# Attention slots with their matmuls grouped by tile shape, and the scores evicted by ScalarE

### What does this kernel compute?

```python
def _L0_attn_ref(x, ...):             # x: 64 x 133 x 64, h = 8 heads of hd = 8
    qkv = (x @ w_qkv.T + b_qkv).reshape(b, n, 3, h, hd).transpose(2, 0, 3, 1, 4)
    q, k, v = (qkv[0], qkv[1], qkv[2])
    qgr, _ = jnp.linalg.qr(q)
    kgr, _ = jnp.linalg.qr(k)
    attn_grass = jnp.einsum('bhnd,bhmd->bhnm', qgr, kgr) ** 2 * grassman_scale
    dots = jnp.einsum('bhnd,bhmd->bhnm', q, k)
    attn_eucl = dots * scale
    attn_riem = dots ** 2 * riem_scale
    a = jnp.concatenate([attn_eucl, attn_riem, attn_grass], axis=1)
    ...                                # batch norm of the 24 maps
    a = jnp.einsum('oc,bcnm->bonm', conv_w, a) + conv_b[None, :, None, None]
    a = jax.nn.softmax(a, axis=-1)
    out = jnp.einsum('bhnm,bhmd->bhnd', a, v)
    out = out.transpose(0, 2, 1, 3).reshape(b, n, c)
    return out @ w_proj.T + b_proj

h = _L0_tok_ref(x, ...)                # 5 image tokens of 64 for each of 64 samples
h = jnp.concatenate([h, _L0_txt_ref(x_txt, ...)], axis=1)   # and 128 text tokens
h = h + _L0_attn_ref(_layernorm(h, axis=-1), ...)
h = h + _L0_ffn_ref(_layernorm(h, axis=-1), ...)            # shared expert and top 2 of 8
```

### What does the change do?

The PE's slot is put in another order, so that matmuls of one tile shape follow each other: the linear part of a run is taken out of `mixed` and stands beside the dots, the two halves of `mixed` are joined, and the q/k projections, the product with the values, the transposes and the projection are moved. The q/k projections work on the rows of one sample each (64*128 in place of 128*128), for which a DMA loads a copy `x_a` of the normalised rows; their results lie in banks 5 and 6 the other way round. The second query projection becomes 64*64 with its two samples in different rows. The score eviction goes from VectorE (`tensor_scalar`) to ScalarE (`activation` with a bias), and ScalarE's and VectorE's orders change with it. The maxima are spread over the lanes by a `tensor_reduce` over one element in place of `tensor_copy`. The transposes of pair s - 3 go to bank 7 in place of bank 4.

```diff
@@ -272,6 +272,7 @@
         tk10 = [two([2, TOK]) for _ in range(2)]
         ot5 = two([2, TOK])
         mv = [two([3, 2]) for _ in range(2)]
+        x_a = [two([N]) for _ in range(2)]
 
@@ -452,17 +453,35 @@
             a, b1, b2 = within(s, 0, PAIRS), within(s - 1, 0, PAIRS), within(t, 0, PAIRS)
             b3 = within(t3, 0, PAIRS)
 
-            def scores(j):
-
-                if not a:
-                    return
-                dve.wait_ge(ev("lg_done"), RUNS * s + j + 1)
-                need(dve, ev("av_done"), s - 1)
-                for lo, n, c in ((0, RUN - 1, 0), (RUN - 1, 1, 1)) if j == RUNS - 1 else ((0, RUN, 0),):
-                    ins = nc.vector.tensor_scalar(
-                        ll[u][:, :, RUN * j + lo:RUN * j + lo + n, :].rearrange("p b t n -> p b (t n)"),
-                        psum[:, 2:4, lo * N:(lo + n) * N], score_c[:, c:c + 1], None, ALU.add)
-                ins.then_inc(ev("scores_out"), 1)
+            if b3:
+                dve.wait_ge(ev("rs_ready"), t3 + 1)
+                need(dve, ev("t4a_done"), t3)
+                for b in range(2):
+                    nc.vector.tensor_scalar(hn2[:, b, :], h_txt[:, bass.ds(2 * t3 + b, 1), :].rearrange("p a b -> p (a b)"),
+                                            mv[p1][:, b, 0:1], rs[p1][:, b:b + 1], ALU.subtract, ALU.mult)
+                for c in range(2):
+                    ins = nc.vector.tensor_scalar(hn2k[:, c, :], h_tok[:, bass.ds(t3, 1), :].rearrange("p a b -> p (a b)"),
+                                                  mv[p1][0:2 * TOK, 2, 0:1], rs[p1][0:2 * TOK, 2:3], ALU.subtract, ALU.mult)
+                ins.then_inc(ev("hn2_rows"), 1)
+            if b1:
+                dve.wait_ge(ev("t1_done"), s)
+                nc.vector.tensor_reduce(mn, bank[7][:, 0:2 * P].rearrange("p (b c o k) -> p b o c k", b=2, c=2, o=H), AX.XY,
+                                        ALU.max)
+                nc.vector.tensor_reduce(mn5, bank[7][0:2 * TOK, 2 * P:3 * P].rearrange("p (c o k) -> p o c k", c=2, o=H),
+                                        AX.XY, ALU.max).then_inc(ev("mn_done"), 1)
+                dve.wait_ge(ev("mn_done"), s)
+                for c in range(2):
+                    nc.vector.tensor_reduce(mnx[:, :, c], mn.unsqueeze(3).unsqueeze(4).to_broadcast([P, 2, H, 8, 1]), AX.X,
+                                            ALU.max)
+                    ins = nc.vector.tensor_reduce(
+                        mnx5[:, c], mn5.unsqueeze(2).unsqueeze(3).to_broadcast([2 * TOK, H, 8, 1]), AX.X, ALU.max)
+                ins.then_inc(ev("mn_ready"), 1)
+            if b1:
...
@@ -474,24 +493,20 @@
                     half = slice(b * D, b * D + D)
                     ins = nc.vector.tensor_tensor(ot5[half, b, :], bank[4][half, TXT:N], rec[half, TXT:N], ALU.mult)
...
-                dve.wait_ge(ev("mn_done"), s)
-                for c in range(2):
-                    nc.vector.tensor_copy(mnx[:, :, c], mn.unsqueeze(3).to_broadcast([P, 2, H, 8]))
-                    ins = nc.vector.tensor_copy(mnx5[:, c], mn5.unsqueeze(2).to_broadcast([2 * TOK, H, 8]))
-                ins.then_inc(ev("mn_ready"), 1)
-            scores(0)
-            if b1:
-                dve.wait_ge(ev("t2_done"), s)
+            if a:
+                dve.wait_ge(ev("scores_out"), RUNS * s + 2)
+                nc.vector.tensor_tensor(top3, ll[u][:, :, 0:RUN], ll[u][:, :, RUN:2 * RUN], ALU.max).then_inc(ev("top_fold"), 1)
+            if b3:
+                dve.wait_ge(ev("t4a_done"), t3 + 1)
+                need(dve, ev("hn2_ready"), t3 - 1)
+                need(dve, ev("t4b_done"), t3 - 1)
+                nc.vector.tensor_copy(hs2[p1][:, 0:TXT], bank[7][:, 0:TXT])
                 for b in range(2):
-                    nc.vector.tensor_tensor(ll[p1][:, b], ll[p1][:, b],
-                                            bank[7][:, b * N:b * N + N].unsqueeze(1).to_broadcast([P, TILES, N]),
-                                            ALU.subtract).then_inc(ev("sub_done"), 1)
+                    lo = TXT + b * TOK
+                    half = slice(b * D, b * D + D)
+                    nc.vector.tensor_copy(tk10[p1][half, b, :], bank[7][half, lo:lo + TOK])
+                    ins = nc.vector.tensor_copy(hs2[p1][half, TXT:N], bank[7][half, lo:lo + TOK])
+                ins.then_inc(ev("hs2_ready"), 1)
             if b2:
                 dve.wait_ge(ev("pr_done"), t + 1)
                 if isinstance(t, int) and t == 0:
@@ -714,6 +703,13 @@
 
 
 
+            def stage(t, par):
+                if isinstance(t, int):
+                    sp.wait_ge(ev("hn_t_ready"), PAIRS)
+                need(sp, ev("qk_pair_mm"), t - 1)
+                sp.dma_start(x_a[par].unsqueeze(1), hn_t[:, bass.ds(t, 1), :]).then_inc(ev(f"x_loaded{par}"), 16)
+            slots(sp, 0, 2, PAIRS, PAIRS, 2, stage)
+
             pairs_out = out.rearrange("(t b) n d -> t b n d", b=2)
 
             sp.wait_ge(ev("gates_copied"), 1)
@@ -988,17 +984,15 @@
 
 
             def copy_q(t, par):
-                act.wait_ge(ev("q_mm"), t + 1)
+                act.wait_ge(ev("qk_pair_mm"), t + 1)
                 need(act, ev("lg_done"), RUNS * (t - 1))
-                nc.scalar.activation(qq[par].rearrange("p a b -> p (a b)"), bank[6][:, 0:2 * N], ACT.Identity,
-                                     bias=b_qkv[:, 0:1]).then_inc(ev("q_copied"), 1)
+                nc.scalar.activation(qq[par], psum[:, 5:7, 0:N], ACT.Identity, bias=b_qkv[:, 0:1]).then_inc(ev("q_copied"), 1)
 
             def copy_k(t, par):
 
-                act.wait_ge(ev("k_mm"), t + 1)
                 need(act, ev("kbd_ready"), t - 1)
-                flat, k1 = kk[par].rearrange("p s k -> p (s k)"), bank[5][:, N:2 * N]
-                nc.scalar.activation(flat[:, 0:N], bank[5][:, 0:N], ACT.Identity, bias=b_qkv[:, 1:2])
+                flat, k1 = kk[par].rearrange("p s k -> p (s k)"), bank[6][:, N:2 * N]
+                nc.scalar.activation(flat[:, 0:N], bank[5][:, N:2 * N], ACT.Identity, bias=b_qkv[:, 1:2])
                 for c in range(2):
                     nc.scalar.activation(kk[par][:, SLOTS + 1 - c:2 * SLOTS - 2:2, :],
                                          k1[:, 0:TXT].rearrange("p (t c k) -> p c t k", c=2, k=8)[:, c], ACT.Identity,
@@ -1009,7 +1003,7 @@
                 for b in range(2):
                     half = slice(b * D, b * D + D)
                     ins = nc.scalar.activation(kp[par][half].rearrange("p s k -> p (s k)")[:, 0:N],
-                                               bank[5][half, b * N:b * N + N], ACT.Identity, bias=b_qkv[half, 1:2])
+                                               bank[5 + b][half, N:2 * N], ACT.Identity, bias=b_qkv[half, 1:2])
                 ins.then_inc(ev("kp_copied"), 1)
             act.wait_ge(ev("rows_zero"), 1)
             copy_q(0, 0)
@@ -1032,6 +1026,16 @@
                     nc.scalar.activation(vb[u][:, 3 * r:3 * r + 3, :],
                                          bank[5 + r % 2][:, 0:3 * P].rearrange("p (a b) -> p a b", a=3),
                                          ACT.Identity).then_inc(ev("vt_copied"), 1)
+
+                def scores(j):
+
+                    act.wait_ge(ev("lg_done"), RUNS * s + j + 1)
+                    need(act, ev("av_done"), s - 1)
+                    for lo, n, c in ((0, RUN - 1, 0), (RUN - 1, 1, 1)) if j == RUNS - 1 else ((0, RUN, 0),):
+                        ins = nc.scalar.activation(
+                            ll[u][:, :, RUN * j + lo:RUN * j + lo + n, :].rearrange("p b t n -> p b (t n)"),
+                            psum[:, 2:4, lo * N:(lo + n) * N], ACT.Identity, bias=score_c[:, c:c + 1])
+                    ins.then_inc(ev("scores_out"), 1)
 
                 def exponents(b):
                     act.wait_ge(ev("sub_done"), 2 * (s - 1) + b + 1)
@@ -1041,15 +1045,16 @@
                 later = prep and not (isinstance(t1, int) and t1 == 0)
                 if a:
                     squares(0)
-                    squares(1)
                 if later:
                     copy_q(t1, p1)
                 if a:
-                    squares(2)
+                    squares(1)
                 if later:
                     copy_k(t1, p1)
                 if a:
-                    squares(3)
+                    squares(2)
+                if a:
+                    scores(0)
                 if prep:
                     act.wait_ge(ev("v_mm"), t1 + 1)
                     need(act, ev("vbt_ready"), t1 - 1)
@@ -1057,16 +1062,19 @@
                                          bias=b_qkv[:, 2:3]).then_inc(ev("v_copied"), 1)
                     act.wait_ge(ev("p_mm"), t1 + 1)
                     need(act, ev("q2_mm"), t1 - 1)
-                    nc.scalar.activation(pm[p1][D:P].rearrange("p a b -> p (a b)"), bank[5][D:P, 0:P],
+                    nc.scalar.activation(pm[p1].rearrange("p a b -> p (a b)"), bank[5][:, 0:P],
```

(178 more changed lines are left out.)

6 lines of the change are left out of this document (removed).

### Where does the old version spend its time?

How to read it: one execution, slowest core, us unless ns; L and a number is a source line. 1 busy time by engine, 2 the same in 40 slices (tenths; PEclk the granted TensorE clock), 3 DMA queues, 4 the chain that set the end, 5 groups by cost and what they waited for, 6 DMA issues and landing times.

```text
span 1493.0 us, 40181 instructions
## 1 busy us (share of the span) xinstructions
PE 1331.5 (89%) x14839; PEld 967.2 (65%) x14839; DVE 1016.0 (68%) x2495; ACT 702.1 (47%) x1533; POOL 683.1 (46%) x607
## 2 busy tenths in 40 slices
PE   4999849990699999999999999999826999999998
PEld 2767525550466767676776676767525888888887
DVE  4553278868367877787777777877765666666665
ACT  2443212220255555555555555555313666666665
POOL 1222576014277878787878787878420000000000
PEclk9755769995699999999999999999957999999999
DMA  8200011000000000000000000000002333333332
GB/s 108 46 4 4 18 25 20 1 1 0 0 2 2 2 1 0 0 0 0 0 0 0 0 0 0 0 0 0 1 0 98 95 123 95 104 115 96 123 94 66
DMA packets 47105, 46.46 MB, mean 31 GB/s; under 512 B 40112, under 2 KB 41904, under 8 KB 42960
## 3 DMA queue, kind: packets, MB, share of 16 engines
q1 hardware_dynamic: 45008, 43.71, 11.0%
q0 software_dynamic: 2048, 2.10, 0.7%
HBM read 42.81 MB, written 2.98 MB: 31 GB/s over the span
## 4 chain that ended last, share of the span: by engine, by line
PE 77%; DVE 17%; issue 3%; ACT 1%; DMA 1%; POOL 0%; SPq 0%; DVEq 0%; ACTq 0%; POOLq 0%
PE bank L1655 11%; PE bank L1673 10%; PE bank L1500 10%; PE bank L1524 9%; PE bank L1517 5%; PE bank L1550 5%; DVE arena L462 3%; PE bank L1339 3%; PE bank L1460 2%; PE bank L1440 2%; DVE arena L492 2%; PE bank L1326 2%; PE bank L1306 1%; PE bank L1431 1%; PE bank L1366 1%
## 5 line engine op out<-in xcount | busy, mean ns | idle before, releaser
L1091 ACT ACTIVATE arena<-bank,b_col 128x266 f32<-128x266 f32 x576 | 232.6, 483 | 144.5 <-PE bank L1655 144.4
L606 DVE TENSOR_TENSOR arena<-arena 128x532 f32<-128x532 f32 x256 | 179.2, 710 | 121.0 <-ACT arena L1091 109.1
L1027 ACT ACTIVATE arena<-bank 128x798 f32<-128x798 f32 x192 | 160.5, 836 | 179.2 <-PE bank L1500 179.1
L462 DVE TENSOR_SCALAR arena<-bank,score_c 128x798 f32<-128x798 f32 (+2 forms) x128 | 104.7, 839 | 126.7 <-PE bank L1524 125.5
L1500 PE MATMUL bank<-arena 64*128 64x133 f32 x2304 | 184.2, 293 | 3.0 <-ACT arena L1027 2.4
L1655 PE MATMUL bank<-arena,w_both 64*128 64x133 f32 x2304 | 175.4, 290 | 0.9 <-DVE arena L594 0.9
L1500 PEld LDWEIGHTS bank<-arena 64*128 64x128 f32 x2304 | 146.4, 188 | 43.2 <-issue 32.6
L899 POOL COPY arena<-hn_t 128x133 f32 (+1 forms) x32 | 9.5, 300 | 355.2 <-PE bank L1655 349.1
L837 POOL TENSOR_TENSOR arena<-arena,head_of 128x2304 f32<-128x2304 f32 x32 | 133.0, 4155 | 73.1 <-ACT arena L1006 73.1
L1524 PE MATMUL bank<-arena,mix 64*64 64x399 f32 x1536 | 165.6, 516 | 0.0
L1673 PE MATMUL bank<-arena,w_s 128*64 128x133 f32 x2304 | 165.4, 283 | 0.0
(11 more groups left out here) (327 smaller groups left out, 2455.0 us busy)
## 6 DMA issues: line engine op xcount, KB each, us to landing
arena<-gate_table SPq DMA_DIRECT2D x32, 1064.0 KB
out_dram<-arena SPq DMA_DIRECT2D x64, 32.0 KB
arena<-in_x_dram SPq DMA_DIRECT2D x1, 1344.0 KB, 16.1
arena<-in_x_dram SPq DMA_DIRECT2D x1, 1328.0 KB, 18.6
w_both<-in_L_ffn_W1p_dram SPq DMA_DIRECT2D x2, 512.0 KB
h_txt<-root_table,arena POOLq DMA_INDIRECT x64, 2.4
out_dram<-arena SPq DMA_DIRECT2D x64, 1.2 KB
w_s<-in_L_ffn_W2p_dram SPq DMA_DIRECT2D x2, 256.0 KB
```

What stands on the lines that cost most here:

```text
L462: ins = nc.vector.tensor_scalar(ll[u][:, :, RUN * j + lo:RUN * j + lo + n, :].rearrange("p b t n -> p b (t n)"), psum[:, 2:4, lo * N:(lo + ...
L606: nc.vector.tensor_tensor(h, h, gates[par][:, e].unsqueeze(1).to_broadcast([P, 2, 2, N]), ALU.mult).then_inc(ev("weighted"), 1)
L1027: nc.scalar.activation(sq[i % 2][(u + i // 2) % 2], psum[:, 0:2, 0:W], ACT.Square).then_inc(ev("sq_done"), 1)
L1091: nc.scalar.activation(hg[e][:, c].rearrange("p (b n) -> p b n", b=2), psum[:, 2 * (e % 3):2 * (e % 3) + 2, c * N:c * N + N], ACT.Gelu, bi ...
```

### How long did it take before?

| What | Value |
| --- | --- |
| Time, 3 runs | 1507.88 us median (1496.81, 1507.88, 1510.19) |
| Profiled execution: its time, its span | 1494.77 us, 1493.0 us |
| Busy share of the span, PE / DVE / ACT / POOL | 89% / 68% / 47% / 46% |
| Score eviction on VectorE, line 462, 128 calls | 104.7 us, mean 839 ns over all sizes |
| Squares on ScalarE, line 1027, 128x798 from PSUM, 192 calls | 160.5 us, mean 836 ns |
| Building the keys on GpSimd, line 837, 32 calls | 133.0 us, mean 4155 ns |
| Exponentials on ScalarE, line 1038, 64 calls | 76.4 us, mean 1194 ns |

### What happened to the run time?

The kernel now needs 9.7% more time.

The changed kernel took 1649.74 us (median of 4 runs, 1645.98 to 1651.22), the kernel before 1503.12 us (median of 4, 1496.81 to 1510.19): 1.097 times the time, 95% interval 1.0907 to 1.1033. It is slower by 9.7% where 1,448 us was forecast.

The account below looks back on a forecast made before the run. TensorE was taken to bound the attention stage; 2.4 us less work and 0.8 us of new waits gave a slot near 19.8 us, 32 slots times 1.65 or 53 us saved: 1,448 us, 1,422 to 1,482 with 8 chances in 10.

Parts of the forecast that it names:

- TensorE sets the pace in the attention stage: Attention stage before the change: TensorE busy 298.58 us of 300 at full clock, about 21.4 us in each slot.
- VectorE drops to about 13.5 us and fits; GpSimd's 17.2 us fit; new waits come to 0.8 us a slot: Attention slot: VectorE falls from 16.6 to about 13.5 us, GpSimd has under 2 us to spare, new waits 0.8 us.
- ScalarE's sum: Attention slot: three evictions add about 2.7 us to ScalarE's 11.6 us, some 14.3 us of a 19 us slot.
- 2.4 us less TensorE work and 0.8 us of new waits, a slot of 19.8 us: Attention slot: shape changes 1.7 us, q/k projections 0.5, second query projection 0.2 saved; 19.0 us plus 0.8 us waits.
- The cost of a change of tile shape, 0.17 us, ten times: TensorE's attention slot: 23 changes of tile shape before, 13 after, at 0.17 us each, saving 1.7 us.
- The rows that I had scaled: Profile times of 8 and 16 records, expert line and mixing, giving about 0.19 or 0.2 us once per group.
- The strongest way to a slower kernel: Linear parts wait for ScalarE's three evictions and GpSimd, about 1 us each: slot 22.4 us, about 1,535 us; slower by over 1%: 0.04.

### Why was the prediction wrong?

**The main cause.** The change put the normalisation of the rows of pair s - 3 first in VectorE's slot, where it meets GpSimd's building of the keys. Its two 128x64 `tensor_scalar` calls do not run beside that work: they took 6.43 us together, from 809.90 to 816.33 us, while GpSimd built from 810.01 to 816.29 us; with GpSimd made to wait until VectorE's rows were done the two took 0.54 us, at the same place. The maxima that TensorE's second transposes need stand behind them in VectorE's order, so TensorE stood still for up to 4.8 us in each of 29 slots, and after that it was granted 0.50 of its clock (1.2 GHz) for about 5 us of work, so that the work from those transposes to the next mixing took 5.99 us in place of 4.11 us. Those two, 4.8 and 1.9 us, are the 6.6 us by which a slot of 27.3 us exceeds the 20.68 us measured with this block alone moved back. The proof is in the times: with the block moved back the kernel took 1466.88 us, with nothing moved and one wait added on GpSimd 1452.01 us (one run), against 1649.74 us for the change and 1503.12 us for the kernel before (1494.27 us beside these two).

The Trainium skill, "SBUF — State Buffer", section "Who interferes with whom", says that `copy`, `cast` and `tensor_scalar` can run in a mode that takes a port pair shared with GpSimd, that whoever issues first gets it for the whole instruction and the other "fully blocks", and that `tensor_reduce` never contends on trn2. The traces agree: `tensor_scalar` was held 2.2 to 4.3 us a call and `tensor_copy` 2.17 to 4.03 us, each to the end of GpSimd's instruction, while `tensor_reduce` beside the same build took 0.29 us. On who comes first they agree where the lead was 1.2 us; the 0.11 us by which the held call was stamped ahead of the build does not fit the rule as it stands, and whether the stamps are that exact is not shown. That the calls run in such a mode is the page's explanation; no trace names a mode.

**What the prediction said, point by point.**

- *TensorE sets the pace in the attention stage.* Right for the kernel before (298.58 us busy of 300), wrong after: 243.44 of 300.
- *VectorE drops to about 13.5 us and fits; GpSimd's 17.2 us fit; new waits come to 0.8 us a slot.* This is the step that failed. I added up each engine's durations as if they were its own and checked only whether each sum fits in a slot. They are not independent, and neither sum shows when two instructions meet. VectorE's new order, the part of the diff that decided the time, had no term in the sum at all. In place of 0.8 us of waits the change brought 4.8 us of standing still and 1.9 us at the lower clock; VectorE was busy 19.6 us of each slot (215.39 us in 11 slots), most of the excess in the 6.4 us of the two held calls. ScalarE's sum was right (14.1 us a slot with the block moved back, 14.3 forecast). The trace of the kernel before had the sign: the same 128x64 call ranged from 301 to 1025 ns there, and a `tensor_tensor` of only 128x10 from 161 to 2144 ns (shortest, median, longest):

```profile
L522 DVE TENSOR_SCALAR arena<-h_txt,arena x46: 301/590/1025, 510.8 to 983.3; 128x64 f32 x46
...
L554 DVE TENSOR_TENSOR arena<-arena x24: 161/2134/2144, 498.2 to 991.9; 128x10 f32<-128x10 f32 x24
```

- *The spread by a reduction.* I gave it no weight. With the rows moved back and the spread by copies again the kernel took 1623.79 us, against 1466.88 us with reductions: in the shorter slot that one part of the change is worth 157 us, and without it the change was a loss even with the rows moved back.
- *2.4 us less TensorE work and 0.8 us of new waits, a slot of 19.8 us.* Right in sign only. Once the collision is taken away a slot is 20.68 us, so 0.77 us come off and not 1.65, and the kernel gains 27 us, not 53. By the rows of 300 us, TensorE's busy time in a slot fell from 21.35 to 20.02 us, 1.3 us and not 2.4, and its idle time rose from 0.10 to 0.66 us, 0.56 us and not 0.8. The records hide short waits in the busy time, so both terms were off: less TensorE work saved than 2.4 us, and more waits than the idle time shows. What arrived: the three mixings take 4.5 us a slot in place of 4.9, the q/k projections 0.57 in place of 1.10, the second query projection 0.2 to 0.3 in place of 0.60; about 1.3 us. What did not: the nine groups of dots and linear parts take 8.0 us, 0.25 us of it a wait before the fifth dots, where they had taken 7.9 (nine times 0.88), though five of them now follow a group of their own tile shape. Four of the nine start 0.05 or 0.06 us after the ScalarE instruction that they wait for: the first linear part started at 802.90 us, when the evictions had ended at 802.85 us, and the fifth dots at 813.85 us, when the squares had ended at 813.80 us; the second dots and the third linear part likewise. What of this is due to the single buffers in banks 0 to 3 and what to the evictions being on ScalarE was not separated. The other 0.43 us of idle time lie before the first transposes. They wait for a fold of the maxima that took 2.29 us a call beside a GpSimd product, where it took 0.44 or 0.82 us in the kernel before, so this wait is read as the same kind of meeting; no run took it away.
- *The cost of a change of tile shape, 0.17 us, ten times.* Borne out for the mixings: 16 mixing records in one piece took 1.50 us in the kernel before, where two pieces of 8 took 0.83 to 0.88 each. For the dots it was too high: with the block moved back, the first and the fourth dots, which a group of their own shape follows without a wait, took 0.78 us to the next group's start where every such group took 0.88 us before, so 0.10 us. The rows that I had scaled showed the cost of one more group, and I took it for the cost of a change of shape. The Trainium skill, "TensorEngine Tiling (Array Packing)", section "Key Properties", says that changing the tiling mode drains TensorE; the trace agrees, with the 0.10 us of the dots.
- *The strongest way to a slower kernel.* I looked for it on ScalarE (four waits of about 1 us more, 22.4 us a slot, 1,535 us; four such waits on 19.8 us make 23.8 us, so that sum was wrong too). ScalarE's evictions and squares do stand on the new chain, but the idle time seen for them is 0.25 us a slot; the loss came over VectorE and GpSimd, which I had called safe.

### What carries over to other kernels?

When a diff reorders VectorE beside a busy GpSimd, go through VectorE's SBUF-to-SBUF copies, `tensor_scalar` and two-input operations one by one and ask which GpSimd instruction runs at that time; a call of 0.3 us can cost the whole of a 4 us build, and the later ones of the order as well. A small operation whose time in the profile ranges over several times its minimum is the sign of such a meeting, even if it costs nothing yet. The cures are cheap: a form that isn't held (here a reduction over one element), another place, or a wait that makes the long GpSimd instruction come second. And a shift of 1 us in an in-order engine is to be followed through everything behind the moved block.

### What did the runs show that I had not expected?

- A wait added to GpSimd, and nothing else, made the kernel 12% faster (1649.74 to 1452.01 us, one run): with the short calls 1.2 us ahead, the long instruction pays 1.16 us of idle time where the short ones paid 5.9 us.
- The holding lasts to the end of GpSimd's instruction and does not depend on the size of the held one: a copy of 10x64, which takes 0.17 us alone, took 2.17 us beside a build of 2.16 or 2.17 us, in two kernels.
- It goes the other way too: where VectorE's fold of 128x798 (0.99 us, from 802.97 us) was under way in the kernel with the rows moved, GpSimd's product of 128x1152 took 2.64 us in place of 2.17.
- A stop of 4.7 us cost TensorE about 1.9 us more in the following work, by the granted clock of 0.50 after it; stops of 0.43 us in a slot left the clock at 1.00 over the whole 300 us.
